# Eight-core decoder stack: order of the latent attention's steps, and the last expert pair in two PSUM banks

**Profiler page.** How to read it: one execution, slowest core, us unless ns; L and a number is a source line. 1 busy time by engine, 2 the same in 40 slices (tenths; PEclk the granted TensorE clock), 3 DMA queues, 4 the chain that set the end, 5 groups by cost and what they waited for, 6 DMA issues and landing times.

```text
span 164.0 us, 3400 instructions; the slowest of 8 cores (162.7 to 164.0 us)
## 1 busy us (share of the span) xinstructions
PE 155.7 (95%) x1345; PEld 124.2 (76%) x1345; DVE 100.2 (61%) x273; ACT 60.7 (37%) x158; POOL 6.7 (4%) x17
## 2 busy tenths in 40 slices
PE   7989999989999999999999999999899989999991
PEld 7967677675985667794559778888678889999980
DVE  1456788987555479989330847064893257747564
ACT  3131345545321723248426452030883114331310
POOL 2000000000370000000000000000011000000000
PEclk9999999999999999999999999999999999999999
DMA  6899999999989999898000079920000000000000
GB/s 145 230 249 289 247 229 361 336 311 300 363 296 295 234 323 325 278 357 278 8 0 0 6 252 294 328 89 0 0 0 4 0 0 4 0 0 0 4 0 34
DMA packets 5244, 26.51 MB, mean 162 GB/s; under 512 B 984, under 2 KB 1581, under 8 KB 3373
## 3 DMA queue, kind: packets, MB, share of 16 engines
q1 hardware_dynamic: 5229, 26.30, 52.7%
HBM read 26.17 MB, written 0.13 MB: 160 GB/s over the span
## 4 chain that ended last, share of the span: by engine, by line
PE 87%; DVE 7%; issue 2%; ACT 2%; ACTq 0%; POOL 0%; DVEq 0%; POOLq 0%
PE ps L375 31%; PE ps L384 7%; PE ps L727 4%; PE ps L850 3%; PE ps L809 3%; PE ps L449 2%; PE ps L792 2%; PE ps L668 2%; PE ps L597 2%; PE ps L822 2%; PE ps L697 2%; PE ps L443 2%; PE ps L782 2%; PE ps L410 2%; DVE arena L1494 2%
## 5 line engine op out<-in xcount | busy, mean ns | idle before, releaser
L375 PEld LDWEIGHTS ps<-HT,dw 128*128 128x128 f32 x208 | 24.6, 192 | 0.8 <-issue 0.5
L375 PE MATMUL ps<-HT,dw 128*128 128x128 f32 x208 | 24.9, 276 | 0.0
L375 PE MATMUL ps<-dw,HT 128*128 128x512 f32 x48 | 22.6, 603 | 0.5 <-ACT HT L907 0.5
L375 PEld LDWEIGHTS ps<-dw,HT 128*128 128x128 f32 x48 | 8.4, 190 | 8.4 <-issue 7.5
L384 PE MATMUL ps<-warm 128*128 128x128 f32 x82 | 13.8, 329 | 1.0 <-POOL warm L1116 1.0
L384 PEld LDWEIGHTS ps<-warm 128*128 128x128 f32 x82 | 12.6, 238 | 1.4 <-POOL warm L1116 1.0
L889 ACT ACTIVATE nt<-mv,const 128x1 f32<-128x1 f32 (+1 forms) x11 | 3.2, 295 | 20.3 <-DVE mv L1162 17.3
L1109 ACT ACTIVATE arena<-ps,fb 128x128 f32<-128x128 f32 x18 | 5.5, 365 | 13.4 <-PE ps L375 13.3
L1086 ACT ACTIVATE arena<-ps,arena 128x256 f32<-128x256 f32 x16 | 7.3, 484 | 4.9 <-DVE arena L1494 4.9
L1569 DVE SCALAR_TENSOR_TENSOR arena<-ps,fb,arena 128x128 f32<-128x128 f32 x18 | 5.4, 347 | 6.0 <-ACT arena L1109 6.0
L1585 DVE SCALAR_TENSOR_TENSOR X<-ps,CB,X 128x256 f32<-128x256 f32 x16 | 7.7, 484 | 1.5 <-DVE arena L1569 0.5
(11 more groups left out here) (240 smaller groups left out, 286.0 us busy)
## 6 DMA issues: line engine op xcount, KB each, us to landing
arena<-in_fold_out SPq DMA_DIRECT2D x4, 1152.0 KB, 12.5
dw<-in_ffn_in SPq DMA_DIRECT2D x3, 1024.0 KB, 12.6
arena<-in_fold_q SPq DMA_DIRECT2D x2, 1152.0 KB, 14.2
dw<-in_ffn_out SPq DMA_DIRECT2D x1, 2304.0 KB, 15.0
dw<-in_wv SPq DMA_DIRECT2D x4, 512.0 KB, 7.5
dw<-in_wg SPq DMA_DIRECT2D x4, 512.0 KB, 5.0
dw<-in_wo SPq DMA_DIRECT2D x1, 2048.0 KB, 16.2
dw<-in_ffn_in SPq DMA_DIRECT2D x1, 1536.0 KB, 8.4
```

The lines of the kernel that those rows point to most:

```text
L375: last = pe.matmul(dst, lhsT(c), rhs(c), start=(c == 0), stop=(c == C - 1))
```

**Old kernel.**

| | us |
|---|---|
| median of the timed runs | 166.36 |
| the profiled execution's own time | 165.83 |
| its span on the slowest core, core 7 | 164.0 |
| spans of the eight cores | 162.7 to 164.0 |
| TensorE busy | 155.7 (95%) |
| VectorE busy | 100.2 (61%) |
| ScalarE busy | 60.7 (37%) |
| the chain that ended last, share of TensorE | 87% |
| the chain that ended last, share of VectorE | 7% |
| TensorE, 112 to 116 us, busy of 4.00 | 3.97 |
| TensorE, 116 to 120 us, busy of 4.00 | 3.44 |
| VectorE, 116 to 120 us, busy of 4.00 | 3.38 |
| ScalarE, 116 to 120 us, busy of 4.00 | 3.46 |
| TensorE, 160 to 164 us, busy of 4.00 | 0.58 |

**Computes.**

```python
# latent attention, 16 heads, 256 keys of 64 latent values
q_hk = (hidden_q @ Wq.T).reshape(b, s, H, K)
q_big = jnp.einsum('bshk,hkq->bshq', q_hk, w_kc_q)
kv_rope = kv_c * cos[None] + _rotate_half(kv_c) * sin[None]
q_r = jnp.einsum('bshq,hqr->bhsr', q_big, W_qr)
k_r = jnp.einsum('bld,hdr->bhlr', kv_rope, W_kr)
attn = softmax(jnp.einsum('bhsr,bhlr->bhsl', q_r, k_r))
ctx_c = jnp.einsum('bhsl,bld->bhsd', attn, kv_rope)
out = jnp.einsum('bhsd,hkd->bshk', ctx_c, w_kc_kv).reshape(b, s, H * K) @ Wo.T
...
# experts: 16 routed ones (top 2 by sigmoid) and 2 shared ones, every one computed on every token
y = gelu(x @ g + gb) * (x @ w1 + b1)
experts = y @ w2 + b2
return x + sum(shared) + sum(combine * routed)
```

**Modification.**

`qe1` is computed in one piece right behind `qe0`, all eight score steps follow, and only then the transposes; VectorE scales `qe1` right behind `qe0` and takes six maxima ahead of the copy of `px0`. The second expert of the last pair gets a bank of its own (`gu9`), with its own signals: Gelu and `gated` of the first expert can run once its four products are there. In the last output bank the bias product comes first.

```diff
--- before.py
+++ after.py
@@ -104,10 +104,10 @@
     order += ["ft3", "ht71", "fw3", "rb"]
     shifted = {name: (order.index(name) - 1) % 8 for name in order[order.index("ok1"):-1]}
 
-    E_STEPS = ["qe0", "qe1+", "sc0", "sc1", "sc2", "sc3", "qe1-", "px0", "sc4", "sc5", "px1", "sc6", "sc7", "px2", "px3", "cx0+",
-               "px4", "ex0=", "is0", "px5", "cx0-", "px6", "cx1", "px7", "is1", "ex0+", "cx2", "ex0-"]
-
-    E_DVE = ["qe0", "sc0", "sc1", "sc2", "sc3", "qe1", "px0", "sc4", "sc5", "px1", "sc6", "sc7", "px2", "is0", "px3", "px4", "is1",
+    E_STEPS = ["qe0", "qe1", "sc0", "sc1", "sc2", "sc3", "sc4", "sc5", "sc6", "sc7", "px0", "px1", "px2", "px3", "cx0+", "px4",
+               "ex0=", "is0", "px5", "cx0-", "px6", "cx1", "px7", "is1", "ex0+", "cx2", "ex0-"]
+
+    E_DVE = ["qe0", "qe1", "sc0", "sc1", "sc2", "sc3", "sc4", "sc5", "px0", "px1", "sc6", "sc7", "px2", "is0", "px3", "px4", "is1",
              "px5", "cx0", "cx1", "cx2"]
     E_ACT = [f"sc{j}" for j in range(8)] + ["is0", "px6", "px7", "is1"]
     order += [name.strip("=+") for name in E_STEPS if not name.endswith("-") and name != "ex0+"]
@@ -116,9 +116,9 @@
     F_PAIRS = NE // 2
     F_ORDER = ["ht81", "lg", "gu0", "gu1"]
     for p in range(F_PAIRS):
-        F_ORDER += ([f"gu{p + 2}"] if p + 2 < F_PAIRS else []) + (["cb"] if p == 0 else []) + [f"fo{p}"]
+        F_ORDER += ([f"gu{p + 2}"] if p + 2 < F_PAIRS else []) + (["gu9"] if p + 3 == F_PAIRS else []) + (["cb"] if p == 0 else []) + [f"fo{p}"]
     order += F_ORDER
-    E_BANKS |= {name: (n + 3) % 8 for n, name in enumerate(F_ORDER)}
+    E_BANKS |= {name: (n + 3) % 8 for n, name in enumerate(name for name in F_ORDER if name != "gu9")} | {"gu9": 0}
     E_BANKS |= shifted | {"rc1": 3}
     banks = Banks(order, E_BANKS)
 
@@ -837,22 +837,27 @@
                 pb = fill(f"gu{p}")
                 pe.wait_ge(loaded[f"fin{min(p // 2, 3)}"], 16)
                 for e in range(2):
+                    if e and p == F_PAIRS - 1:
+                        full(last, f"gu{p}")
+                        pb = fill("gu9")
                     for x in range(2):
                         last = chunks(pb[:, tile(2 * e + x)], lambda c: FI[:, 2 * p + e, x, c, :], own)
-                full(last, f"gu{p}")
+                full(last, "gu9" if p == F_PAIRS - 1 else f"gu{p}")
 
             def experts_out(p):
 
+                pb = fill(f"fo{p}")
+                if 2 * p >= E:
+                    evac("cb")
+                    pe.matmul(pb[:, 0:D], CBT[:], b2[:], start=True, stop=False)
                 evac(f"gu{p}")
-                pb = fill(f"fo{p}")
                 for e in range(2):
                     if 2 * p + e < E:
                         last = pe.matmul(pb[:, e * D:(e + 1) * D], YC[:, 2 * p + e, :], FO[:, 2 * p + e, :], start=True, stop=True)
                     else:
-                        last = pe.matmul(pb[:, 0:D], YC[:, 2 * p + e, :], FO[:, 2 * p + e, :], start=(e == 0), stop=False)
-                if 2 * p >= E:
-                    evac("cb")
-                    last = pe.matmul(pb[:, 0:D], CBT[:], b2[:], start=False, stop=True)
+                        if e:
+                            evac("gu9")
+                        last = pe.matmul(pb[:, 0:D], YC[:, 2 * p + e, :], FO[:, 2 * p + e, :], start=False, stop=(e == 1))
                 full(last, f"fo{p}")
 
             experts_in(0)
@@ -1106,6 +1111,8 @@
             for p in range(F_PAIRS):
                 pb = full(f"gu{p}")
                 for e in range(2):
+                    if e and p == F_PAIRS - 1:
+                        pb = full("gu9")
                     own.mark(act.activation(Y[:, 2 * p + e, :], pb[:, tile(2 * e)], ACT.Gelu, bias=fb[:, 0, 2 * p + e:2 * p + e + 1]),
                              s["y_ready"], 2 * p + e + 1)
 
@@ -1562,14 +1569,18 @@
 
             def gated(p):
 
-                dve.wait_ge(s["y_ready"], 2 * p + 2)
+                split = p == F_PAIRS - 1
+                dve.wait_ge(s["y_ready"], 2 * p + 1 if split else 2 * p + 2)
                 pb = ps[:, banks.bank(f"gu{p}"), :]
                 for e in range(2):
                     n = 2 * p + e
+                    if e and split:
+                        dve.wait_ge(s["y_ready"], n + 1)
+                        pb = ps[:, banks.bank("gu9"), :]
                     ins = dve.scalar_tensor_tensor(out=YC[:, n, :], in0=pb[:, tile(2 * e + 1)], scalar=fb[:, 1, n:n + 1],
                                                    in1=Y[:, n, :], op0=ALU.add, op1=ALU.mult)
-                    if e:
-                        evac(ins, f"gu{p}")
+                    if e or split:
+                        evac(ins, "gu9" if e and split else f"gu{p}")
                     else:
                         own.step(ins)
```

**Estimate beforehand.** TensorE ends nearly every step of the chain, but VectorE paces it in the attention's first half. Attention 0.8 us plus tail 0.55 us gives 1.35 us: 166.36 - 1.35 = 165.0 us, range 164.1 to 166.3 us.

**Effect.** Change in run time: -0.69%.

The changed kernel took 165.12 us (median) against 166.59 us for the kernel before in the same rounds, a ratio of 0.9931 with a 95% interval of 0.9905 to 0.9957: 1.15 us less by the ratio, between 0.7 and 1.6 us. That is within 2%. The medians lie 1.47 us apart because they count every execution, also the slow ones, in which some cores show a lower granted clock, while the ratio is that of the fast ones alone.

The account below looks back on a forecast made before the run.

Parts of the forecast that it names:

- The tail, one Gelu and one gating less behind the last matmul: End of the experts: first expert's Gelu and gating hide under the second's matmuls, removing about 0.55 us before the sums.
- The bias product ahead of the outputs is worth nothing: Last output bank: moving the bias product gives nothing, since VectorE is busy with the sums until then.
- VectorE's list paces the first half of the attention, and its 0.62 us wait for scores goes: First half of attention: VectorE's ordered maxima, scaled queries and copies pace TensorE; VectorE's 0.62 us idling for scores 4 and 5 disappears.
- From there VectorE has the same work, 0.2 us earlier and without the 0.62 us hole: Attention from the second query block at 113.4 us: fourth copy and softmax shares come about 0.8 us earlier.
- behind that TensorE is packed: After the attention's shares: TensorE has no slack and hands on the 0.8 us gained.
- stays just ahead: Attention: ScalarE starts exponentials about 0.3 us later, loses its 0.54 us wait, and so remains just ahead.
- the 0.54 us wait: Attention, kernel before: ScalarE idles 0.54 us for VectorE's maxima; forecast to go.
- A lower clock through gathered waits of TensorE: Attention: ScalarE's later start and TensorE's waits between transposes delay shares, lower the clock; about 167.0 us; slower by over 2%: 0.02.

**Why the prediction was nearly right: the tail about as forecast, the attention by half.**

Forecast were 165.0 us in a range of 164.1 to 166.3 us, as 0.8 us out of the attention and 0.55 us out of the tail (the last Gelu, gating, output matmuls and sums of the experts), and 0.94 for a time within 2%. Measured were 165.12 us and a ratio of 0.9931 (0.9905 to 0.9957). That the time came within 0.12 us is in part luck: the interval holds both the forecast 1.35 us and the 0.98 us that the stretches give, so the clock could not tell them apart, and the attention gave little over half of its 0.8 us. The main cause of the gain is that waits between engines went away at two places, with no matmul added or removed: 0.53 us behind the last input-side matmul of the experts (that stretch fell from 4.42 to 3.89 us, to 0.01 us on every core) and 0.45 us in the attention (from 22.21 to 21.76 us). With the second bank alone the tail was 3.88 to 3.89 us and the attention 22.21 us; with the attention's order and the bias product alone it was the other way round, 4.40 and 21.76 us. The two gains add and don't touch each other.

**The tail, one Gelu and one gating less behind the last matmul (0.55 us forecast, 0.53 us measured): right, though the forecast doesn't show where 0.55 comes from.** Half of the two Gelus (0.63 us) and two gatings (0.61 us) that it names would be 0.62 us. A pair takes less than two single instructions: alone the Gelu takes 0.37 us and the gating 0.35 us, so each of them gave back 0.26 us. The gap of 0.48 us between gating and the first weighed sum, which the forecast let stand, stood at 0.46 us. The Trainium skill (Perfetto Trace Analysis, section Optimizing Scalar/DVE Operations) says that where these engines aren't saturated but leave bubbles on others, breaking up instructions may let work complete sooner. No run here breaks up an instruction; giving each instruction of a pair its own signal did let the work complete sooner, by 0.53 us.

**The bias product ahead of the outputs is worth nothing: right.** With it first and one bank, the tail was 4.40 instead of 4.42 us; with it last and two banks, the tail was as short as with it first, 3.88 to 3.89 us. It does cost TensorE time: with it first the last output matmul ends 3.41 us after the last input-side matmul instead of 3.21 us, 0.05 us before VectorE's last sum starts, so a further cut of VectorE's work in the tail would soon meet TensorE.

**VectorE's list paces the first half of the attention, and its 0.62 us wait for scores goes: right.** VectorE's list ends in the softmax shares. In the kernel before, in the changed one and in all variants but one, the attention lasted 10.33 to 10.35 us from the shares on, and TensorE took up the spread shares 0.05 to 0.07 us after GpSimd had them ready. When seven of the eight maxima read half their keys, the attention got 0.36 us shorter, and that is the one exception; when all exponentials did half their work, it got 0.00 us shorter; when ScalarE started 0.86 us earlier by another order of the steps, it got 0.12 us longer, as much as VectorE's shares came later.

**"From there VectorE has the same work, 0.2 us earlier and without the 0.62 us hole": this step failed.** That gave 0.8 us and overlooked what VectorE would find behind the scaling of the second block. TensorE starts the first pair of scores only after both query blocks, at 113.37 us, and VectorE's first maximum starts at 114.54 us, while the scaling runs out after 0.69 us, at 114.17 us. The new hole is 0.37 us, and 0.2 + 0.62 - 0.37 = 0.45 us is what the attention gave. The kernel before already showed the size: its first scores start at 112.44 us and its first maximum at 113.61 us, 1.17 us later, and 0.69 us of scaling can't cover that. The removed wait was counted, the one that the new order creates was not. Before, the first maximum had started 0.86 us earlier against the first query matmul, and the four maxima covered the second half of the query block. The order with the second query block between the scores confirmed the working: there the list began 0.2 us later and had a hole of 0.27 us, and the shares came 0.1 us later. The forecast's "behind that TensorE is packed" held, in that it handed on all that the attention gave: from the attention's end to the last input-side expert matmul it was 25.51 to 25.52 us in both kernels.

**ScalarE "stays just ahead": right, by 0.36 us, but with one size wrong.** Its first exponential came 0.86 us later against the first query matmul (forecast: 0.3 us), for the same reason as VectorE's first maximum; the 0.54 us wait went, and its last exponential ended 12.94 instead of 12.73 us after that matmul. That it lay close behind is shown by the cut maxima: the shares came 0.93 us earlier, yet the attention gained 0.36 us; with the exponentials cut as well it gained 0.93 us, the whole of it. So ScalarE kept back 0.57 us of the 0.93 us by which VectorE's list had been shortened.

**A lower clock through gathered waits of TensorE, at about 167.0 us: did not occur.** In the profiled executions the granted clock was 0.998 to 1.000 of full speed (2.4 GHz) on all cores after the change, 0.995 to 1.000 before, and on core 7 it was 1.00 in every stretch of 4 us from 104 to 160 us in both. Nor did the waits grow: from 116 to 120 us TensorE was busy for 3.52 us of 4 us, before for 3.44 us.

The measured 1.15 us is 0.17 us more than the 0.98 us of the stretches. The interval is wider than that, and the start of the attention differs by over a microsecond between cores and executions, so nothing more is read into it.

**What to carry to other kernels.**

When an order of steps is changed, list for the pacing engine not only the waits that go but also, step by step, what it will find when it arrives: here a removed wait of 0.62 us came with a new one of 0.37 us, because 0.69 us of work had to cover over 1 us of matmuls. A link of the chain of waits is worth what a cut of it shows: ScalarE's exponentials stood in the chain of the changed kernel, and halving them gave nothing, while cutting them together with VectorE's maxima gave more than the two cuts apart. Where a last stage is a pair behind one signal, two signals give back the first half's latency, once.

**What the runs showed of the hardware.**

In the profiled executions, stretches behind the last load of weights are repeated to 0.02 us on eight cores and over all the kernels with one order, while whole executions of one kernel differ by 1 us and more (one core began its attention 5 us after its neighbours and then needed the same 21.40 us for it). A gain of 0.3% that twelve timed runs could not separate from nothing was read from one profile.

A score matmul contracts over 64 rows and takes about 0.12 us in the row of the changed kernel (3.72 us for 32), and a matmul over 128 rows with as many columns 0.22 us (1.73 us for 8 in the chain of waits). The kernel gives the two row halves different banks in turn. The Trainium skill (TensorEngine Tiling (Array Packing), section Key Properties) says that different tiles of the array can load weights and multiply in parallel. The trace agrees: two halves take about the time of one whole. The half matmuls aren't shorter each, by the profile's modelled ends (0.376 us a record against 0.380 us for the output matmuls of 128 rows), but start in half the distance; and their 32 weight loads of 0.187 us, 6.0 us together, lie within 3.32 us, where 8 loads of 128 rows (0.191 us each) take 1.60 us.

The 0.46 to 0.48 us between the last gating and the first of the four closing sums follows the gating, not the matmuls, in all four versions of the tail: the four output matmuls that the first sum needs end 0.37 to 0.39 us ahead of it with two banks and, estimated from the 0.88 us that they take in the chain of waits, about 0.9 us with one. In the pairs before, the same two instructions are 0.1 us apart. What it is stays open.
